# The softmax denominators of an attention block: the sum of two key tiles' exponentials on VectorE is dropped, and each tile is multiplied by ones

### What is the reference?

```python
# x: (16, 2048, 1024) float32; 16 heads of 64; causal attention, then a feed-forward block
x = x + attn(layernorm(x), w_q, w_k, w_v, w_o)
x = x + ffn(layernorm(x), rail_maker, rail_up_proj, w_cproj)

def attn(x_BSE, w_q, w_k, w_v, w_o):
    q, k, v = (einsum('BSE,EHK->BSHK', x_BSE, w) for w in (w_q, w_k, w_v))
    logits = einsum('BSHK,BMHK->BSHM', q, k) / sqrt(64)
    probs = softmax(logits + causal_mask, axis=3)      # the change acts on the sum in this softmax
    out = einsum('BSHM,BMHK->BSHK', probs, v)
    return einsum('BSHK,EHK->BSE', out, w_o)

def ffn(x, rail_maker, rail_up_proj, w_cproj):
    y = einsum('btri,hrij->bthrj', x.reshape(b, t, 64, 16), rail_maker)
    z = einsum('bthrj,hrkj->bthrk', y, rail_up_proj)
    return gelu(z.reshape(b, t, -1)) @ w_cproj.T
```

### Which lines change?

For a full key tile the exponentials of two tiles are no longer added. Each tile's exponentials are multiplied by ones directly behind its value matmuls, as those of a diagonal tile already were. The buffers DS, the signals `dsum` and `dmm`, and the waits on them go: ScalarE's before it writes an EX buffer again, TensorE's before the matmul of a sum, and VectorE's. Nothing else is moved.

```diff
@@ tensor
                                         EX[v % 6][:, 512 * h:512 * h + w],
                                         start=(kt == 0), stop=(kt == 4 * b + 3), tile_position=(0, 64 * h))
-                    if diag:
-                        for h in range(2):
-                            ins = pe.matmul(bank(5)[64 * h:64 * h + 64, lo:lo + w], ones[:, 0:64],
-                                            EX[v % 6][:, 512 * h:512 * h + w],
-                                            start=(kt == 0), stop=(kt == 4 * b + 3), tile_position=(0, 64 * h))
+                    for h in range(2):
+                        ins = pe.matmul(bank(5)[64 * h:64 * h + 64, lo:lo + w], ones[:, 0:64],
+                                        EX[v % 6][:, 512 * h:512 * h + w],
+                                        start=(kt == 0), stop=(kt == 4 * b + 3), tile_position=(0, 64 * h))
                     ins.then_inc(g.value.sem, g.value.tick(s, v))
-                for v in pairs_in[n]:
-                    p, b, kt, _, _ = step_of(v)
-                    if kt == 0:
-                        pe.wait_ge(g.rlog.sem, g.rlog.at(s, p, b - 1))
-                    pe.wait_ge(g.dsum.sem, g.dsum.at(s, v))
-                    for h in range(2):
-                        ins = pe.matmul(bank(5)[64 * h:64 * h + 64, :], ones[:, 0:64],
-                                        DS[(kt // 2) % 2][:, 512 * h:512 * h + 512],
-                                        start=(kt == 0), stop=False, tile_position=(0, 64 * h))
-                    ins.then_inc(g.dmm.sem, g.dmm.tick(s, v))
@@ scalar
                 if n >= 6:
                     act.wait_ge(g.value.sem, g.value.at(s, n - 6))
-                    q = step_of(n - 6)
-                    if q[2] < 4 * q[1]:
-                        act.wait_ge(g.dsum.sem, g.dsum.at(s, n - 6 - q[2] % 2))
@@ vector
-                for v in sums_in[n]:
-                    kt = step_of(v)[2]
-                    dve.wait_ge(g.expo.sem, g.expo.at(s, v + 1))
-                    if kt >= 4:
-                        dve.wait_ge(g.dmm.sem, g.dmm.at(s, v - 4))
-                    dve.tensor_tensor(DS[(kt // 2) % 2][:], EX[v % 6][:], EX[(v + 1) % 6][:], ALU.add
-                                      ).then_inc(g.dsum.sem, g.dsum.tick(s, v))
                 if n - 5 in ends_in:
                     normalized(s, *ends_in[n - 5])
```

More of the change, by code:

```diff
@@ L44 @@
            "unit", "evd", "eva", "sqd", "selm", "bsq", "bias", "cast", "square", "mean", "var", "lgv", "rstd",
-           "nsub", "ln", "score", "expo", "mask", "dsum", "value", "dmm", "avc", "rlog", "rcp", "avt",
+           "nsub", "ln", "score", "expo", "mask", "value", "avc", "rlog", "rcp", "avt",
            "pld0", "pld1", "psum", "pa0", "pa1", "ps", "wl0", "wl1", "wl2", "prod", "zmm", "gelu", "tsum", "add",
@@ L249, in emit_program @@
     EX = [sb("EX%d" % i, [128, 1024], BF16, O_W + 2048 * i) for i in range(6)]
-    DS = [sb("DS%d" % i, [128, 1024], BF16, O_W + 12288 + 2048 * i) for i in range(2)]
     wqs = [sb("wqs%d" % i, [128, 1024], BF16, O_W + 16384 + 4096 * i) for i in range(2)]
@@ L343, in emit_program @@
     values_in = {n: [] for n in range(LAST + 6)}
-    pairs_in = {n: [] for n in range(LAST + 6)}
-    sums_in = {n: [] for n in range(LAST + 6)}
     ends_in = {}
@@ L349, in emit_program @@
         values_in[value_slot(n)].append(n)
-        if kt % 2 == 0 and kt < 4 * b:
-            sums_in[n + 2].append(n)
-            pairs_in[n + 5].append(n)
         if kt == 4 * b + 3:
```

### Where does the old version spend its time?

The page is one execution under the profiler, slowest core; times in us unless marked ns, Lnnn a source line. Parts: engine busy times, 40 slices in busy tenths (PEclk is TensorE's granted clock), DMA queues, the critical chain, the costliest instruction groups (busy, mean ns, idle before and its releaser), DMA issues.

```text
span 2891.4 us, 45979 instructions; the slowest of 8 cores (2880.3 to 2891.4 us)
## 1 busy us (share of the span) xinstructions
PE 2681.0 (93%) x14752; PEld 1144.2 (40%) x14752; DVE 1716.1 (59%) x2841; ACT 1270.1 (44%) x1236; POOL 209.7 (7%) x308
## 2 busy tenths in 40 slices
PE   4698889986999999999988999998699999999999
PEld 2343333332444444444434444433244444444444
DVE  4667777566657666665544565556664554545544
ACT  3277788754232332323303888875433223232230
POOL 0011100000111111110020000000000000000002
PEclk8899999998999999999999999999899999999999
DMA  7355755125999999994472202410243444434446
GB/s 159 64 123 97 157 117 161 23 53 136 259 255 269 279 271 266 268 275 156 164 212 31 22 10 23 125 23 30 73 146 137 141 145 146 144 135 145 146 154 210
DMA packets 136050, 415.50 MB, mean 144 GB/s; under 512 B 42128, under 2 KB 60816, under 8 KB 107024
## 3 DMA queue, kind: packets, MB, share of 16 engines
q1 hardware_dynamic: 54928, 277.02, 29.2%
q0 software_dynamic: 80896, 135.55, 21.8%
HBM read 376.09 MB, written 88.08 MB: 161 GB/s over the span
## 4 chain that ended last, share of the span: by engine, by line
PE 79%; DVE 6%; issue 5%; DMA 5%; ACT 4%; DVEq 0%; ACTq 0%; SPq 0%; POOL 0%; POOLq 0%
PE PS L586 51%; PE PS L374 6%; PE PS L513 5%; PE PS L383 4%; PE PS L539 4%; PE PS L402 4%; PE PS L462 3%; DMA wS<-pzf 3%; ACT EX L702 2%; DVE ln L783 1%; PE PS L555 1%; DMA x<-xt 1%; PE PS L545 1%; DMA wS<-pza 1%; DVE xsb L783 1%
## 5 line engine op out<-in xcount | busy, mean ns | idle before, releaser
L586 PE MATMUL PS<-slot,W 128*128 128x512 bf16 x7168 | 1600.8, 381 | 33.1 <-DVE slot L889 25.7
L586 PEld LDWEIGHTS PS<-slot,W 128*128 128x128 bf16 x7168 | 682.3, 98 | 886.5 <-issue 107.3
L965 DVE TENSOR_TENSOR x<-x,PS 128x512 f32<-128x512 f32 x896 | 610.4, 685 | 674.6 <-PE PS L586 673.9
L676 ACT ACTIVATE slot<-PS 128x2048 bf16<-128x2048 f32 x256 | 480.6, 1877 | 1089.3 <-PE PS L462 1089.2
L702 ACT ACTIVATE EX<-PS,bias 128x1024 bf16<-128x1024 f32 (+3 forms) x640 | 614.9, 991 | 194.5 <-PE PS L513 180.4
L889 DVE TENSOR_TENSOR slot<-slot,slot 128x2048 bf16<-128x2048 bf16 x256 | 311.1, 1218 | 0.4
L513 PE MATMUL PS<-qT,kT 64*128 64x512 bf16 (+3 forms) x1280 | 226.6, 356 | 34.7 <-ACT EX L702 33.2
L539 PE MATMUL PS<-EX,vst 128*64 128x512 bf16 (+3 forms) x1280 | 190.6, 360 | 12.8 <-DVE EX L921 9.5
L374 PE MATMUL PS<-ln,wks 128*128 128x512 bf16 x512 | 138.4, 402 | 43.3 <-DVE ln L783 30.0
L513 PEld LDWEIGHTS PS<-qT,kT 64*128 64x128 bf16 x1280 | 63.1, 93 | 245.0 <-issue 239.3
L383 PE MATMUL PS<-wvs,ln 128*128 128x256 bf16 x1024 | 138.3, 276 | 5.9 <-DVE qT L803 5.4
(11 more groups left out here) (89 smaller groups left out, 1446.8 us busy)
## 6 DMA issues: line engine op xcount, KB each, us to landing
W<-wS SPq DMA_DIRECT2D x224, 1024.0 KB, 5.6
x<-xt SPq DMA_DIRECT2D x12, 2048.0 KB, 25.1
pwf<-wcp POOLq DMA_DIRECT2D x48, 512.0 KB, 9.1
wS<-pwf POOLq DMA_DIRECT2D x48, 512.0 KB, 11.5
wS<-pzf POOLq DMA_DIRECT2D x48, 512.0 KB, 7.3
y<-x POOLq DMA_DIRECT2D x64, 256.0 KB, 4.1
xs<-xt SPq DMA_DIRECT2D x4, 2048.0 KB, 11.5
pwa<-wcp POOLq DMA_DIRECT2D x16, 512.0 KB, 9.0
```

The costliest lines, as they stand in the source:

```text
L586: ins = pe.matmul(bank(e), W[k % 3][:, e * 1024 + j * 128:e * 1024 + j * 128 + 128], op[:, j * 512:(j + 1) * 512], start=(j == 0 and ph in ...
L676: act.activation(slot[where[u][blk]][:, (r % 2) * 2048:(r % 2) * 2048 + 2048], PS[:, 2048:4096], AF.Gelu).then_inc(g.gelu.sem, g.gelu.tick ...
L965: dve.tensor_tensor(to, to, bank(e), ALU.add).then_inc(g.add.sem, g.add.tick(s, u, idx))
```

### What were the times without the change?

| | |
|---|---|
| time, median of 3 runs | 2893.38 us |
| time of the profiled execution | 2893.31 us |
| its span, slowest core | 2891.4 us |
| PE busy | 2681.0 us (93%) |
| DVE busy | 1716.1 us (59%) |
| ACT busy | 1270.1 us (44%) |
| PE share of the chain that ended last | 79% |
| mean granted TensorE clock, slowest core | 0.975 |

### What was expected?

The prediction took TensorE as the limit in the second sequence, with waits left in the first; 20 us more there plus 7 us in the first made 27 us more, 2920 us, range 2902 to 2937 us.

### Faster or slower?

New time over old: 1.0063, so slower.

The kernel after takes 2912.52 us against 2893.38 us before, a ratio of 1.0063 with a 95% interval of 1.005 to 1.0076: 19 us longer. Both times are medians of five runs; in two of the runs before (3125 and 3138 us) and one after (3273 us) the cores had a lower granted clock, and the ratio and its interval are of the other runs alone.

The account below looks back on a forecast made before the run.

Parts of the forecast that it names:

- The limit in the second sequence: Second sequence's attention: TensorE, busy 49.5 of 50 us, is the limit; about 20 of 22 added us lengthen the kernel.
- The 2 us that the forecast took off: Second sequence, last pair of heads: perhaps 2 us of added matmuls are hidden, as ScalarE leads more often there.
- The cost of a pair: TensorE in attention: each added pair of ones matmuls costs 0.23 us; 192 pairs cost 44 us, 22 in each sequence.
- The first sequence: First sequence's attention: about 15 us, half of TensorE's 31 us of waits, set against 22 us added, leaving 7 us more.
- The rest: Feed-forward stages, outside attention: claimed not to change.
- The strongest way to the other side: First sequence's middle: VectorE sets the pace, relief returns all three waits, second sequence's exponentials come sooner; about 2885 us.

### Why was the prediction right?

The kernel became slower by 19 us because TensorE, which is full in most of attention, got 192 more pairs of ones matmuls, and only part of that was hidden or paid back by what VectorE no longer does. With the matmuls added and VectorE's sums kept, attention took 30.7 us more; with the sums taken away and the matmuls not added, 9.6 us less; with both, 20.7 us more. Outside attention the two kernels differ by 1.0 us, which is no more than those stages scatter by (1969.6 to 1971.4 us over the five kernels). Point by point:

- **The limit in the second sequence.** The forecast was that TensorE, busy for 49.5 of 50 us, lets nothing through, so that 20 of the added 22 us show. Measured: 18.0 us. With the added matmuls alone it was 20.1 of 20.7 us. So TensorE is the limit there. The 2 us that the forecast took off were put down to added matmuls being hidden in the last pair of heads, and there only 0.3 of 2.6 us came off with the matmuls added alone (the granted clock was lower in that pair too, so somewhat more may have been hidden). What came off beyond that is what taking the sums away gives, some 2 us, of which part is the granted clock and the rest no larger than the scatter. The number was nearly right, its reason wasn't: that is luck.
- **The cost of a pair.** It was taken as 0.23 us, from the starts of two value pairs and the ones pair behind them (0.46 us for two). The first pair of such a run takes 0.24 us and each one behind it 0.216, and all the added pairs stand behind it. So the work is 192 x 0.216 = 41.5 us and not 44, 20.7 us a sequence and not 22. Only 1.3 us a sequence, but the reason is plain: an average that took in the head of a run was used for work added behind it.
- **The first sequence.** The forecast put 15 us of hidden and regained waits against 22 us of work and left 7. Measured: +2.7 us. This is the term that was mis-sized: about 18 us came off, not 15. Of the 20.7 us of added matmuls 10.1 were hidden (with the sums kept the sequence grew by 10.6 us), and with the sums taken away and no matmuls added it was 7.4 us shorter. The forecast saw both kinds, in TensorE's waits for exponentials (17.4 us), masks (8.7) and evacuated projections (5.4), and took half of these 31.5 us; the half was a guess. The runs show something else in two places. The three waits fell by 10 us, by a third and not by half, but TensorE's whole idle time from 130 to 590 us fell from 41.1 to 26.9 us, so 4 us came from waits that the forecast didn't count. About 1 us more is the granted clock: TensorE had the lower of its two levels, 1.2 instead of 2.4 GHz, for 15.4 us of the sequence before and for 13.2 after (mean over the cores). The 3 us that are left of the 18 these profiles don't name. And the masks, which the forecast had come sooner, were waited for no less when the sums alone went (8.0 and 8.4 us, mean over the cores); the evacuated projections and their squares were waited for less (8.9 and 4.5 us).
- **Where.** In the stretch in which VectorE also prepares weights and normalizes (head pairs 2 to 5 of the first sequence, VectorE busy for 45 of 60 us) the change made the kernel faster, 245.6 to 242.1 us; everywhere else in attention it made it slower, by 24.2 us. The net is the difference of these. The 3.5 us are near to what a stage scatters by, but TensorE's idle time there fell from 27.1 to 16.8 us with them.
- **The rest.** The feed-forward stages and the prologue were forecast to stay, and took 1969.6 against 1970.6 us.

The strongest way to the other side, that the relief returns all the waits and the kernel ends at 2885 us, didn't happen: the relief is worth 9.6 us in all while the matmuls cost three times that. Nor do the rows lead to 2885 us: with all three waits (31.5 us) returned, 44 us of matmuls would still leave 12 us more, and TensorE's waits for exponentials in the second sequence, 11.1 us, would bring that to about 2895 us. TensorE's three waits went from 31.5 to 21.6 us, and those for exponentials, the largest, only from 17.4 to 13.8.

The Trainium skill (TensorEngine Tiling (Array Packing), section Tiling Modes, Key Properties) says that a change of tiling mode drains TensorE while tiles of one mode work in parallel. The trace agrees: two heads' matmuls on the two halves of the array start 3 to 4 ns apart, a pair starts 0.216 us behind the last inside the run of one mode, and 0.31 us lie between the start of the last ones pair and that of the scores, which use another mode. Since the added pairs stand among the value matmuls of the same mode, none of them brought a further change of mode with its 0.1 us; before the change the ones pairs stood in the same run too.

### What carries over to other kernels?

Work moved from an engine with room to the one that is full costs nearly its full length where that engine is full (20.1 of 20.7 us in the second sequence), however small it looks beside what the other engine loses: here 131 us off VectorE gave 9.6 us and 41.5 us onto TensorE cost 30.7. Price it stage by stage, since the same change was worth -3.5 us where VectorE was loaded and +18.0 us where it wasn't; and where the work stands in a run of its own kind, take the spacing of starts inside the run as its price.

To find what a two-sided change is made of, build each side alone: a kernel that leaves out the added matmuls and one that keeps the dropped sums without a reader gave parts that add up to the whole within about 2 us in each stage, which is also how finely one profile of each can be read. Look at the granted clock before reading a difference of that size as the work of a change.

### What did the runs show that was not expected?

With VectorE's sums taken away and the odd tiles' ones matmuls left out, the last head pair of the second sequence took 80.0 to 80.1 us on three cores and 83.2 to 83.5 on the other five, in one execution of one kernel. Core 0, one of the long ones, over its pair and over 3.4 us of it, then core 3, one of the short ones, over its pair and over the last part of it:

```profile
1888.80:1972.20 83.40, 75.82 (x412) 30.18 (x414) 39.75 (x78) 52.80 (x70) 0.00 (x0) 0.94 0.11 17
1957.70:1961.10 3.40, 3.40 (x10) 1.20 (x9) 1.44 (x3) 1.63 (x2) 0.00 (x0) 0.50 0.00 0
...
1896.30:1976.40 80.10, 73.05 (x416) 29.86 (x416) 39.72 (x77) 52.80 (x69) 0.00 (x0) 0.97 0.12 19
1959.40:1976.40 17.00, 13.84 (x76) 5.19 (x76) 13.14 (x22) 10.73 (x15) 0.00 (x0) 1.00 0.00 1
```

Both cores do the same work in the pair (412 and 416 matmuls shown, VectorE busy for 39.7 us and ScalarE for 52.8 on either). The granted clock was 0.94 on the longer and 0.97 on the shorter. On each core TensorE waits for 2.4 us for an exponential 65 us into the pair. Behind that wait the clock fell to the lower level for 3.4 us on all five long cores and on none of the three short ones. A stretch of 3.4 us at half the clock does 1.7 us less of work. The other part lies at the pair's start, where core 0 had two such stretches inside the pair and core 3 one and a part of another. Together that is 5.1 against 2.1 us of lost full clock, a difference of 3.0 us against the 3.3 us by which the pair is longer. So these 3 us are the clock's. They are not to be read as an effect of a change from a single core, and they also make most of the 1.3 us by which this pair, as a mean over the cores, is shorter without the sums.
